# Block-diagonal key tile of a ViT attention: six masked VectorE writes a group, or one clear and six transfers a group

### What does this kernel compute?

```python
h = _L0_tok_ref(x, 16, L0_tok_proj_weight, L0_tok_proj_bias, L0_tok_pinv)
h = jnp.concatenate([jnp.broadcast_to(cls_tok, (h.shape[0], 1, h.shape[2])), h], axis=1)
h = h + _L0_attn_ref(_layernorm(h), w_qkv, b_qkv, w_out, b_out)
h = h + _L0_ffn_ref(_layernorm(h), ffn_in_weight, ffn_in_bias, ffn_out_weight)

# attention
qkv = x @ w_qkv + b_qkv                      # split in 12 heads of 16
scores = jnp.einsum('bhsd,bhtd->bhst', q, k) / jnp.sqrt(jnp.float32(D_K))
attn = jax.nn.softmax(scores, axis=-1)
ctx = jnp.einsum('bhst,bhtd->bhsd', attn, v)
return ctx @ w_out + b_out
# feed-forward
gelu(h @ ffn_in.T + ffn_in_bias, exact) @ ffn_out
```

### What does the change do?

`kbd` is cleared once at the start. `masks` and its semaphore are gone; in its place SyncE issues, for each group, six transfers inside SBUF, one per head, that copy the 16 partitions of that head from `kT` into its block of `kbd`: 16 partitions x 32 rows of 17 floats each. They wait for the same two events as the masks did. For group 0 they are issued ahead of the value transfers, for every other group behind them. TensorE's first score step and ScalarE's next write of `kT` wait for the six transfers.

```diff
--- before.py
+++ after.py
@@ -162,6 +162,7 @@
         x_in = [sem(f"x_in{r}") for r in range(XSLOTS)]
         cls_in, small_in, wqkv_in, late_in, win_in = map(sem, ("cls_in", "small_in", "wqkv_in", "late_in", "win_in"))
         v_in = [sem("v_in0"), sem("v_in1")]
+        k_in = [sem("k_in0"), sem("k_in1")]
         v_stored, vcls_stored, vcls_in = map(sem, ("v_stored", "vcls_stored", "vcls_in"))
         out_done = [sem("out_done0"), sem("out_done1"), sem("out_done2")]
 
@@ -174,8 +175,8 @@
             "act_x1", "act_qk", "act_exp", "act_pt", "act_ct", "act_x2", "act_g", "act_hi1", "act_hi2", "act_w", "act_gh"))
         act_cls_x, act_cls_hi = map(sem, ("act_cls_x", "act_cls_hi"))
 
-        dve_fold, dve_h, dve_xn, dve_lo, dve_k, dve_val, dve_sub, dve_cx, dve_h2, dve_xn2, dve_lo2, dve_out = map(sem, (
-            "dve_fold", "dve_h", "dve_xn", "dve_lo", "dve_k", "dve_val", "dve_sub", "dve_cx", "dve_h2", "dve_xn2",
+        dve_fold, dve_h, dve_xn, dve_lo, dve_val, dve_sub, dve_cx, dve_h2, dve_xn2, dve_lo2, dve_out = map(sem, (
+            "dve_fold", "dve_h", "dve_xn", "dve_lo", "dve_val", "dve_sub", "dve_cx", "dve_h2", "dve_xn2",
             "dve_lo2", "dve_out"))
         dve_ve, dve_chain, dve_cls_xn, dve_cls_lo, dve_cls_val, dve_init, dve_w, dve_gl = map(sem, (
             "dve_ve", "dve_chain", "dve_cls_xn", "dve_cls_lo", "dve_cls_val", "dve_init", "dve_w", "dve_gl"))
@@ -239,6 +240,18 @@
                                      v_dram[g].rearrange("(b t) e -> t b e", t=NP)[:, :, at:at + DK]
                                      ).then_inc(v_in[g % 2], 16)
 
+            def place_k(g):
+
+                sp.wait_ge(act_qk, 2 * g + 1)
+                if g >= 1:
+                    sp.wait_ge(pe_s, STEPS * g)
+                else:
+                    sp.wait_ge(dve_init, 2)
+                for h in range(HH):
+                    at = slice(h * DK, (h + 1) * DK)
+                    sp.dma_start(kbd[at, :, :, h * NT:(h + 1) * NT].rearrange("p a b t -> p (a b) t"),
+                                 kT[at].rearrange("p a (b t) -> p (a b) t", t=NT)).then_inc(k_in[g % 2], 16)
+
             sp.wait_ge(pe_fold, 4)
             sp.dma_start(win_raw, win).then_inc(win_in, 16)
             sp.wait_ge(act_w, 1)
@@ -247,6 +260,7 @@
                 sp.dma_start(dst, src).then_inc(late_in, 16)
             load_x(3)
             load_x(4)
+            place_k(0)
             place_v(0)
             for i in range(G + 2):
                 if i >= 2:
@@ -256,6 +270,7 @@
                     load_x(i + 5)
                 if i + 1 < G:
                     place_v(i + 1)
+                    place_k(i + 1)
             sp.wait_ge(dve_out, TILES * G + 1)
             sp.dma_start(out_c, osc[:]).then_inc(out_done[2], 16)
             sp.wait_ge(out_done[0], 16 * (G // 2))
@@ -320,7 +335,7 @@
 
             def scores(s):
                 g = s // STEPS
-                pe.wait_ge(dve_k, g + 1)
+                pe.wait_ge(k_in[g % 2], 16 * HH * (g // 2 + 1))
                 pe.wait_ge(act_qk, 2 * g + 2)
                 if s >= 1:
                     pe.wait_ge(dve_sub, s)
@@ -655,7 +670,7 @@
                 if f == 0 and g >= 2:
                     act.wait_ge(pe_s, STEPS * (g - 1))
                 if f == 1 and g >= 1:
-                    act.wait_ge(dve_k, g)
+                    act.wait_ge(k_in[(g - 1) % 2], 16 * HH * ((g - 1) // 2 + 1))
                 for m in range(2):
                     bank = half_bank(g, f, m)[0:EH, :]
                     last = with_bias(f, m, bank[:, 0:GT].rearrange("p (b t) -> p b t", t=NP),
@@ -867,16 +882,6 @@
                                   rinv[:].unsqueeze(2).to_broadcast([P, 2 * HEADS, DK]),
                                   ALU.mult).then_inc(dve_cx, 1)
 
-            def masks(g):
-                dve.wait_ge(act_qk, 2 * g + 1)
-                if g >= 1:
-                    dve.wait_ge(pe_s, STEPS * g)
-                for h in range(HH):
-                    ins = dve.tensor_scalar(
-                        kbd[:, :, :, h * NT:(h + 1) * NT].rearrange("p a b t -> p (a b) t"),
-                        kT[:].rearrange("p a (b t) -> p (a b) t", t=NT), mask_s[:, h:h + 1], None, ALU.mult)
-                ins.then_inc(dve_k, 1)
-
             def values(g):
                 dve.wait_ge(pe_v, g + 2)
                 if g >= 1:
@@ -886,6 +891,7 @@
 
             dve.memset(cT[:, 0].rearrange("p h t -> p (h t)"), 0.0).then_inc(dve_init, 1)
             dve.memset(mhalf[:], -0.5)
+            dve.memset(kbd[:].rearrange("p a b e -> p (a b e)"), 0.0)
             for r in range(2):
                 for m in range(2):
                     ins = dve.memset(qT[:, r, m, QT:QW], 0.0)
@@ -961,7 +967,6 @@
             low_1(1)
             embedded(2, 1)
             values(0)
-            masks(0)
             norm_stats_1(2)
             for i in range(G):
                 prj, emb = i + 1 < G, i + 2 < G
@@ -975,7 +980,6 @@
                     softmax_top(s1)
                     embedded(a + 1, 0)
                     context(s0, summed)
-                    masks(p)
                     summed = softmax_sum(s1)
                     low_1(a)
                     context(s1, summed)
@@ -1024,8 +1028,6 @@
                     norm_1(a)
                 if i == 1:
                     values(p)
-                if prj:
-                    masks(p)
                 if i == G - 1:
                     finished(i - 2, 1)
```

### Where does the old version spend its time?

How to read it: one execution, slowest core, us unless ns; L and a number is a source line. 1 busy time by engine, 2 the same in 40 slices (tenths; PEclk the granted TensorE clock), 3 DMA queues, 4 the chain that set the end, 5 groups by cost and what they waited for, 6 DMA issues and landing times. The chain is left out here.

```text
span 228.4 us, 5722 instructions
## 1 busy us (share of the span) xinstructions
PE 212.8 (93%) x2301; PEld 192.7 (84%) x2301; DVE 156.3 (68%) x379; ACT 117.3 (51%) x252; POOL 32.4 (14%) x34
## 2 busy tenths in 40 slices
PE   6599999859998999999999999999999999789994
PEld 1477699849888979999999999999999989679894
DVE  1723336686779977787877778777877877866634
ACT  0203002733535792399239914981597398277670
POOL 0721003432401201020111012001200100100000
PEclk9999999967999999999999999999999999999999
DMA  5989249235250122243221013002210122010001
GB/s 139 368 211 425 109 143 396 113 31 178 24 150 6 35 22 51 28 155 30 72 26 12 3 69 33 6 3 70 28 10 3 37 47 25 0 37 3 3 34 52
DMA packets 34651, 18.20 MB, mean 80 GB/s; under 512 B 27713, under 2 KB 31681, under 8 KB 34497
## 3 DMA queue, kind: packets, MB, share of 16 engines
q1 hardware_dynamic: 33536, 16.49, 26.2%
q10 hardware_dynamic: 1088, 1.35, 2.4%
HBM read 14.56 MB, written 3.27 MB: 78 GB/s over the span
## 5 line engine op out<-in xcount | busy, mean ns | idle before, releaser
L1081 POOL TENSOR_TENSOR rstd<-ve,mhalf 128x2 f32<-128x2 f32 (+1 forms) x18 | 12.6, 701 | 165.6 <-DVE ve L828 165.6
L268 PE MATMUL d<-wf,x_s 128*128 128x192 f32 x168 | 29.9, 331 | 0.6 <-DVE wf L906 0.6
L935 DVE TENSOR_TENSOR gl_lo<-pinv_s,gl_hi 128x512 fp32r<-128x512 f32 (+1 forms) x26 | 17.7, 681 | 17.6 <-ACT gl_hi L690 17.6
L674 ACT ACTIVATE xs<-xn 128x384 fp32r<-128x384 f32 (+1 forms) x18 | 9.1, 505 | 38.9 <-DVE xn L834 38.9
L268 PEld LDWEIGHTS d<-wf,x_s 128*128 128x128 f32 x168 | 27.0, 190 | 1.9 <-DVE wf L906 1.0
L268 PE MATMUL d<-xT,win_hi 128*128 128x256 f32 x138 | 26.2, 286 | 0.0
L875 DVE TENSOR_SCALAR kbd<-kT,mask_s 96x544 f32<-96x544 f32 x48 | 23.2, 548 | 1.4 <-ACT kT L648 1.4
L268 PE MATMUL d<-w_s,gl_hi 128*128 128x384 f32 x90 | 21.4, 353 | 0.1
L268 PEld LDWEIGHTS d<-xT,win_hi 128*128 128x128 f32 x138 | 20.1, 188 | 1.3 <-ACT xT L670 0.3
L268 PE MATMUL d<-xT,wqkv_hi 128*96 128x256 f32 (+1 forms) x90 | 19.6, 298 | 1.0 <-ACT xT L670 1.0
L686 ACT ACTIVATE pinv_s<-d,bin_s 128x256 f32<-128x256 f32 x46 | 19.0, 465 | 1.1 <-PE d L268 1.0
(11 more groups left out here) (134 smaller groups left out, 441.4 us busy)
## 6 DMA issues: line engine op xcount, KB each, us to landing
x_s<-xt SPq DMA_DIRECT2D x8, 768.0 KB, 6.4
wt_s<-wt SPq DMA_DIRECT2D x8, 288.0 KB, 9.6
v_dram<-wt_s SPq DMA_DIRECT2D x8, 192.0 KB, 2.0
vbd<-v_dram SPq DMA_DIRECT2D x96, 16.0 KB, 2.0
out_p<-wt_s SPq DMA_DIRECT2D x8, 192.0 KB, 1.9
wt_s<-win SPq DMA_DIRECT2D x1, 1152.0 KB, 5.7
pinv_s<-pinvt SPq DMA_DIRECT2D x4, 256.0 KB, 10.7
wqkv_raw<-wqkv ACTq DMA_DIRECT2D x1, 864.0 KB, 8.1
```

Source lines behind the costliest of these rows:

```text
L268: return pe.matmul(out, lhsT, rhs, start=start, stop=stop)
L674: return act.activation(xs[:, at:at + n, 0, :], xn[:, at:at + n, :], ACT.Copy)
L935: dve.tensor_tensor(gl[1][:, at, cols], gl_raw[:, n % 2, 0:k * w].rearrange("p (c n) -> p c n", c=k), gl[0][:, at, cols].bitcast(F32), ALU ...
L1081: pool.tensor_tensor(rstd[:, ln, at:at + n], ve[:, ln, at:at + n], mhalf[:, 0:n], ALU.pow).then_inc(pool_rstd, 1)
```

### How long did it take before?

| | |
|---|---|
| median of 3 runs | 230.93 us (229.41 to 231.24) |
| profiled execution, its own time | 230.24 us |
| its span | 228.4 us |
| mean granted TensorE clock | 0.985 |
| TensorE matmul busy | 212.8 us, 93% |
| VectorE busy | 156.3 us, 68% |
| ScalarE busy | 117.3 us, 51% |
| DMA packets | 34651, of which under 512 B 27713 |

### Did it help?

New time over old: 1.2217, so slower.

The changed kernel takes 281.74 us (281.21 to 282.49), against 231.0 us for the kernel before: a ratio of 1.2217, 95% interval 1.2155 to 1.2278. The profiled execution has a span of 280.0 us at a mean granted clock of 0.907; before it was 228.4 us at 0.985.

The account below looks back on a forecast made before the run. TensorE, busy 93% of the span, was taken as the bound. Key waits of 37 to 65 us, VectorE's relief giving back a few and the clock taking some, were taken as 50: 281 us, range 262 to 302.

Parts of the forecast that it names:

- The path before the change: TensorE's score products: only the first group's masks hold it up, by 2.7 us; removing 23 us of masks frees almost nothing.
- Copies behind values: SyncE's queue: key copies behind twelve value transfers land 4.7 to 8.5 us after the group's last value issue.
- either bound: Key landing after the last value issue: 4.7 us for issue and landing alone, 8.5 us for the values' drain.
- The other bound: Upper landing time, 8.5 us: a group's 3072 key packets drain like the values' 3072, in about 7 us.
- The waits group by group: TensorE's waits for keys, forecast for each group, from 0.5 to 4 us up to 11 to 15 us.
- the rule as stated: For each group, keys land 4.7 to 8.5 us after its last value issue; scores wait until then.
- The sum: All eight groups' TensorE waits for keys together: 37 to 65 us, with 50 taken.
- The clock: TensorE's clock falls after long waits, as after the first group's, and takes some time; no size given.
- Traffic: Key copies' packets, 3072 of 68 bytes per group: counted only in the landing time, with no separate cost.
- 227 us: Strongest opposite case: copies land before scores everywhere, first wait shrinks, VectorE's relief helps; faster by over 1% got 0.02.

### Why the change made the kernel slower by 51 us, and where the prediction stood

The main cause is the place of the key copies in an in-order queue, behind value transfers that stand there until their values are computed. TensorE waited 47.0 us in eight waits for them (2.7 us before), and the granted clock that fell behind the long waits made its matmuls 8.8 us longer in all. Issuing the same copies ahead of the value transfers in groups 1 to 7, with nothing else changed, brought the kernel from 281.7 to 241.2 us, the waits for keys from 47.0 to 8.6 us and the matmul time from 221.6 to 213.1 us. In the changed kernel SyncE never stood ahead of a key copy for a score step, so the single buffer of the key tile was not what held them.

**The path before the change.** Groups are counted from 0 to 7. It was said that the masks were off the path except for the first group. That is right, and a run without masks and without copies shows how much there was to gain at all: it took 225.9 us against 230.8, and the whole gain was made by the second score step. The masks of the other seven groups ran beside TensorE's work: TensorE was 93% busy and had its keys 0.5 to 3 us before it used them (masks of group 2 done at 79.36, scores at 80.45). Two things were missed about the first group. Its six masks took 4.84 us, and not the 2.5 to 3.1 us that were given for every group. And its wait was priced at 2.7 us without the clock behind it: with the masks left out the first score step came 2.8 us earlier and the second 4.9 us, and the matmul time fell by 2.5 us, from 212.8 to 210.3.

**Copies behind values.** It was said that the keys would land 4.7 to 8.5 us after the group's last value transfer was issued. The scores of groups 1, 2, 3, 6 and 7 began 6.1 us after it, those of groups 4 and 5 7.2 and 7.1 us. That is inside the range, but it is made up otherwise than was assumed for either bound. One key copy of 512 packets takes 0.66 us to issue (3.96 us for six), not the 0.45 us of a value transfer of 256 packets, and it lands 2.6 us after its issue began, not 2.0. The other bound, that 3072 packets need 7 us because the values needed it, is too high: a transfer of twice the packets did not take twice the time (its source is SBUF, where that of the values is HBM, so the packets are not the only difference). The transfers' records (shortest, median and longest, then issue to landing) in the changed kernel:

```profile
L252 SPq DMA_DIRECT2D kbd<-kT x48: 591/630/1537, 44.9 to 236.8; - x48
...
DMA to landing us min/median/max: 2.6/2.6/3.5
```

The Trainium skill, "DMA: Bandwidth & Descriptors", section "Anatomy of one DMA — SWDGE (gpsimd) path", gives about 2.0 us of fixed cost for a transfer and puts most of it down to the receipt of the write. The copies here are issued by SyncE and not by GpSimd; with 2.0 us for 16 KB of values and 2.6 us for 34 KB of keys the trace is near that figure and above it for the keys.

**The waits group by group.** The forecast was 2 to 3 us for group 0, 7 to 12 for group 1, 11 to 15 for group 2, 8 to 12 for group 3, 0.5 to 4 each for groups 4 to 6, 7 to 11 for group 7. Measured were 4.2 (of which 2.7 stood there before), 10.2, 12.9, 8.7, 1.2 three times, and 7.4. Seven groups lie inside, most of them in the lower half; group 0 is off by a little more than 1 us. For group 4 the rule as stated (4.7 to 8.5 us after the last value issue at 120.28, against scores at 126.00) gives no wait to 2.8 us and not 0.5 to 4; the 1.2 us measured lies in both. The reason for the pattern was right too. Where the values of a group are projected early (groups 4 to 6), the value issues end within 1 us of the keys being written, and the copies start almost at once: 159.19 us for the end of the value issues and 159.41 for the keys of group 4 in the changed kernel. Where the values come late (groups 1, 2, 3 and 7), finished keys lie for many microseconds behind transfers that wait for something else. The keys of group 2 were written at 70.28 us before the change, and its value transfers were over only at 86.96. In the changed kernel they were written at 84.4 us, SyncE stood until 90.97 for the values to be stored, and the first of the group's key copies was issued at 101.39. The four long waits of groups 1, 2, 3 and 7, 39.1 us together, are made up of 24.4 us in which the six copies were issued and landed (6.1 us each) and 14.7 us before that, while the value transfers ahead of them were still going out.

**The sum.** The waits were forecast as 37 to 65 us with 50 taken. They came to 44.3 us more than before. The clock was named but left without a price, and it is the term that was mis-sized: 8.8 us of matmul time. A size for it stood in the trace of the kernel before: after its wait of 2.7 us the kernel before already ran 6 us of group 0 at a granted clock of 0.59 (49.7 to 55.7 us). The waits at 44.3 and the clock at 8.8, less 1.5 us of other idle time, make the 51.6 us of span. The predicted 281 us and the measured 281.7 agree closely because the waits taken were about 6 us too high and the clock was left out; that closeness is partly luck, the direction and the cause are not.

**Traffic.** The 24576 packets of the copies (the profile counts 25343 more below 512 bytes) were not blamed in the sum, and rightly: with the same copies issued at the same place but read by nobody, the kernel took 236.1 us. The trace puts most of those 5 us down to one semaphore and not to contention: ScalarE may not overwrite the keys before they are copied and waited 5.8 us for it ahead of the keys of group 2, and TensorE lost 3.1 us and ran the next 6 us at a granted clock of 0.50. From the first score step of group 3 to that of group 7 the lag stayed at 6.3 us.

**The way to a gain.** 227 us was named for the case that copies cost nothing. The run without copies shows that this is about the floor, 225.9 us. With the keys ahead of the values the kernel still took 241.2 us: the first group's keys still need 4.3 us where the masks needed 2.7, and the keys push the values back by about 4 us of issue, which made TensorE wait 6.8 us for values. Putting the copies on another queue was not tried, nor was another order for single groups. The Trainium skill, "Perfetto Trace Analysis", section "DMA Optimizations", says that balancing transfers over the engines that can issue them may help where the generation of their descriptors is the bottleneck. No run here shows what it would give.

### What carries over to other kernels?

Before work is moved from an engine to a transfer, look up when its input is ready, when its output is wanted, and what stands ahead of it in the queue at that time; a transfer behind others that wait for something else inherits their wait. Busy time taken off an engine that nobody waits for is worth nothing, and a run that leaves the work out altogether shows in one measurement how much there is to win. Count a long TensorE wait twice: once as the wait, and once as the lower clock behind it. Here five waits of 4.2 us or more were each followed by 4.6 to 6.1 us at the lower clock, and the matmul time grew by 8.8 us.

### What did the runs show of the hardware?

- In the changed kernel the granted clock was at the lower of its two levels (1.2 of 2.4 GHz) when TensorE came back from each of the five waits of 4.2 us or more, and stayed there for 4.6 to 6.1 us; its mean over the next 6 us was 0.50 to 0.62. Behind the waits of 1.2 us it stayed at 1.00.
- For waits between these, the length alone did not tell. Behind 2.7 us (kernel before, 0.59 over the next 6 us) and 3.1 us (copies that nothing reads, 0.50) the clock was low. In the kernel with the keys ahead of the values it stayed at 1.00 behind a wait of 2.8 us in group 1, and fell to 0.50 for 3.5 us behind one of 2.5 us in group 7.
- The issue of a transfer on SyncE's queue took 0.45 us for 256 packets of 64 bytes from HBM and 0.63 us for 512 of 68 bytes from SBUF (medians): less than in proportion to the packets.
- The first group's masks in the kernel before took 4.84 us where the six of group 2 took 2.55; one of the six took 2.77 us. A GpSimd operation of 3.48 us ran from 43.87 to 47.35 us, over the first half of them. In the changed kernel, which has no masks, the VectorE operation in that place is one of 0.17 us; it took 2.89 us and ended with the GpSimd operation, at 47.4 us:

```profile
44.53 2.89 DVE L843 TENSOR_SCALAR ve<-mv 128x2 f32<-128x2 f32 x1
...
43.93 3.47 POOL L1108 TENSOR_TENSOR win_lo<-wt_s,win_hi 128x1536 fp32r<-128x1536 f32 x1 [3.06 <-ACT win_hi L744]
```

  The run without masks and copies shows the same (2.91 us beside 3.47 us). That the one holds the other back is therefore likely, but no run moved the GpSimd operation. If it does, 2.3 of the 2.7 us that TensorE waited for the first masks come from it, an estimate from 4.84 less 2.55 us.
